# Four transformer layers in one kernel: the back half split into two chains with buffers of their own

**Profile.** One profiled execution on the slowest core, in us unless ns is written; L12 is line 12 of the kernel. 1 busy time (PEld: TensorE's weight loads), 2 busy tenths in 40 slices (PEclk: granted clock), 3 DMA queues, 4 the chain that ended last, 5 costly groups with the idle time before them and its releaser, 6 DMA issues.

```text
span 4620.9 us, 58737 instructions
## 1 busy us (share of the span) xinstructions
PE 4110.3 (89%) x22492; PEld 3339.5 (72%) x22492; DVE 2276.4 (49%) x5516; ACT 2078.1 (45%) x5255; POOL 566.5 (12%) x806
## 2 busy tenths in 40 slices
PE   6888999899989989999989999989998999999886
PEld 5677777777777777777777777777777777777774
DVE  3455445544445554546454455454455544454542
ACT  3444444444444444444444444444444444444422
POOL 0011111111111011111011111011111111110111
PEclk9999999999999999999999999999999999999987
DMA  4000000000000000000000000000000000000000
GB/s 167 12 4 14 14 14 10 11 7 14 14 14 10 10 8 14 14 10 14 10 8 14 14 10 13 5 14 14 14 10 12 6 14 14 14 10 10 5 10 6
DMA packets 33430, 69.56 MB, mean 15 GB/s; under 512 B 4192, under 2 KB 12384, under 8 KB 32384
## 3 DMA queue, kind: packets, MB, share of 16 engines
q1 hardware_dynamic: 33152, 65.81, 4.7%
HBM read 57.31 MB, written 8.49 MB: 14 GB/s over the span
## 4 chain that ended last, share of the span: by engine, by line
PE 70%; DVE 20%; ACT 6%; issue 2%; POOL 1%; DMA 0%; SPq 0%; DVEq 0%; POOLq 0%
PE ps_b L420 9%; PE ps_m L420 6%; PE ps_m L412 6%; PE ps_t L485 6%; PE ps_s L465 6%; PE ps_b L412 5%; PE ps_b L429 5%; PE ps_p L412 5%; PE ps_t L404 4%; PE ps_m L429 4%; DVE probs L1062 3%; PE ps_b L404 3%; PE ps_p L451 3%; PE ps_m L578 2%; DVE neg_max L1054 2%
## 5 line engine op out<-in xcount | busy, mean ns | idle before, releaser
L787 ACT ACTIVATE probs_t<-ps_t 128x512 f32<-128x512 f32 x512 | 306.1, 598 | 887.9 <-PE ps_t L404 887.9
L781 ACT ACTIVATE probs<-ps_s,neg_max 128x256 f32<-128x256 f32 x1024 | 476.8, 474 | 439.2 <-DVE neg_max L1054 438.7
L1054 DVE TENSOR_REDUCE neg_max<-ps_s 128x2 f32<-128x512 f32 x512 | 351.1, 686 | 471.3 <-PE ps_s L465 471.3
L451 PE MATMUL ps_p<-ha,w_wqkv 128*128 128x256 f32 x2048 | 489.3, 382 | 3.7 <-ACT ha L764 2.3
L1062 DVE TENSOR_SCALAR probs<-probs,row_rec 128x256 f32<-128x256 f32 x1024 | 461.3, 492 | 18.2
L451 PEld LDWEIGHTS ps_p<-ha,w_wqkv 128*128 128x128 f32 x2048 | 370.8, 191 | 47.5 <-ACT ha L764 2.9
L404 PE MATMUL ps_b<-masks,tmp_back 128*128 128x128 f32 x768 | 147.2, 323 | 258.8 <-DVE tmp_back L1031 159.6
L465 PE MATMUL ps_s<-qk 64*128 64x256 f32 x2048 | 313.7, 427 | 53.7 <-ACT qk L776 52.0
L465 PEld LDWEIGHTS ps_s<-qk 64*128 64x128 f32 x2048 | 194.3, 206 | 192.4 <-issue 105.1
L485 PE MATMUL ps_t<-probs_t,v 128*64 128x256 f32 x2048 | 329.3, 450 | 0.0
L404 PE MATMUL ps_t<-masks,probs 128*128 128x128 f32 x2048 | 322.2, 280 | 7.3 <-issue 2.5
(11 more groups left out here) (197 smaller groups left out, 7374.3 us busy)
## 6 DMA issues: line engine op xcount, KB each, us to landing
adj<-in_adj SPq DMA_DIRECT2D x32, 440.0 KB, 4.4
xa<-in_x SPq DMA_DIRECT2D x32, 256.0 KB, 2.7
mod_rows<-mod_rows_scratch SPq DMA_DIRECT2D x32, 256.0 KB, 3.7
out<-tmp_back SPq DMA_DIRECT2D x32, 256.0 KB, 2.1
w_w<-in_w SPq DMA_DIRECT2D x4, 1024.0 KB, 11.0
g_msa<-mod_rows_scratch SPq DMA_DIRECT2D x32, 128.0 KB, 2.9
cond_row<-in_cond SPq DMA_DIRECT2D x32, 128.0 KB, 3.4
tmp<-in_w_mod SPq DMA_DIRECT2D x13, 256.0 KB, 2.8
```

The source lines that it names most:

```text
L451: last = mm(bank_p[:, c, :], w["wqkv"][:, kk, c * INNER + k * P:c * INNER + k * P + P], ha[:, kk, :], start=(kk == 0), stop=(kk == 1))
L781: last = go(probs[:, hd % 2, tt, :], ps_s[:, hd % 2, tt * TOK:(tt + 1) * TOK], ACT.Exp, bias=neg_max[:, hd % 4, tt:tt + 1], accum_out=row_ ...
L787: go(probs_t[:, hd % 2], ps_t[:].rearrange("p (a b) -> p a b", a=2), ACT.Copy).then_inc(probs_copied, 1)
L1054: V.tensor_reduce(neg_max[:, hd % 4, :], ps_s[:, hd % 2, :].rearrange("p (a b) -> p a b", a=2), AX.X, ALU.max, negate=True).then_inc(max_r ...
```

**Old kernel.**

- time, median of 3: 4627.02 us (4624.61 to 4634.73)
- the profiled execution: 4622.96 us, span 4620.9 us
- TensorE (PE) busy: 4110.3 us, 89%
- weight loads (PEld) busy: 3339.5 us, 72%
- VectorE (DVE) busy: 2276.4 us, 49%
- ScalarE (ACT) busy: 2078.1 us, 45%
- GpSimd (POOL) busy: 566.5 us, 12%
- one pass in the middle, 1999.56 to 2136.95 us: 137.39 us, PE busy 125.58 us, granted clock 0.97
- chain that ended last: PE 70%, DVE 20%, ACT 6%

**Computes.**

```python
x = L0(x, cond)          # modulated LayerNorm, attention with 16 heads of 64, gated; MLP 256-1024-256 (GELU), gated
x = L1(x, cond, mask)    # graph attention, two directions over the first 20 tokens, 16 heads; x + relu(...)
# L2, linear attention
xn = layer_norm(x, norm_g, norm_b)
q = softmax(heads(xn @ Wq + bq), axis=-1); k = softmax(heads(xn @ Wk + bk), axis=1); v = heads(xn @ Wv + bv)
y = einsum('bnhd,bhdl->bnhl', q, einsum('bnhd,bnhl->bhdl', k, v))
x = x + cond * (silu(layer_norm(y) * (1 + scale) + shift) @ out_W + out_b)
# L3, the third layer after the first
h = film1(rmsnorm(x)); Q, K, V = h @ q_w + q_b, h @ k_w + k_b, h @ v_w + v_b
x = x + softmax(Q @ K.T * D ** -0.5) @ V @ proj_w + proj_b
x = x + gelu(film2(rmsnorm(x)) @ mlp_w1 + mlp_b1) @ mlp_w2 + mlp_b2
```

**Change tried.** Back is split into "lin" (the linear attention of sequence i-2) and "l3" (the first part of the third layer of sequence i-2, with "end" its rest, of sequence i-3). Each has semaphores, work tiles, statistics and a normalised input of its own; the two PSUM banks stay common. The order of steps changes: `stats1`, `z1`, `norm_t1`, `lin_k` and `lin_q` go from places 5 to 7 to places 1 to 3, ahead of the MLP of the third layer's rest; `o3` goes from place 16 to place 1 of the next pass and `proj3` to place 2; the two MLPs' second half goes from place 5 to place 6; `self_t` goes from 8 to 9. The residuals are added in place, the small copies of the modulation columns are dropped, and three products of a row on GpSimd have half the elements.

```diff
-    (1, "A"): (("end", "proj3"), ("mid", "attn_proj")),
-    (2, "A"): (("end", "z4"),),
-    (2, "C"): (("mid", "z0"), ("end", "norm_t4"), ("end", "xr6")),
-    (3, "C"): (("mid", "norm_t0"), ("mid", "xr2")),
-    (4, "C"): (("end", "up3_0"), ("mid", "up0"), ("end", "up3_1"), ("end", "down3_0"), ("mid", "up1"), ("mid", "down0"),
-               ("end", "down3_1"), ("mid", "down1")),
-    (5, "C"): (("end", "up3_2"), ("mid", "up2"), ("end", "up3_3"), ("end", "down3_2"), ("mid", "up3"), ("mid", "down2"),
-               ("end", "down3"), ("back", "stats1"), ("mid", "down")),
-    (6, "A"): (("back", "z1"),),
-    (6, "C"): (("back", "norm_t1"), ("mid", "x2_t"), ("back", "xr4")),
-    (7, "A"): (("back", "lin_q"), ("back", "lin_k")),
-    (7, "C"): (("mid", "self_feat"),),
-    (8, "A"): (("back", "lin_v"), ("back", "lin_k_t")),
-    (8, "C"): (("mid", "self_t"), ("back", "lin_q_t"), ("back", "lin_ctx")),
-    (9, "A"): (("mid", "gat_kvw"), ("mid", "gat_k")),
-    (9, "C"): (("back", "lin_y"),),
-    (10, "A"): (("back", "z2"),),
-    (10, "C"): (("back", "norm_t2"),),
+    (1, "A"): (("lin", "stats1"), ("lin", "z1"), ("end", "o3"), ("mid", "attn_proj")),
+    (1, "C"): (("lin", "norm_t1"),),
+    (2, "A"): (("end", "proj3"),),
+    (2, "C"): (("mid", "z0"), ("lin", "lin_k")),
+    (3, "A"): (("end", "z4"), ("lin", "lin_kexp")),
+    (3, "C"): (("mid", "norm_t0"), ("end", "norm_t4"), ("lin", "lin_q"), ("mid", "xr2"), ("end", "xr6")),
+    (4, "A"): (("end", "up3_0"), ("mid", "up0")),
+    (4, "C"): (("end", "up3_1"), ("end", "down3_0"), ("mid", "up1"), ("mid", "down0"), ("end", "down3_1"), ("mid", "down1")),
+    (5, "A"): (("lin", "lin_qexp"),),
+    (6, "A"): (("end", "up3_2"), ("mid", "up2")),
+    (6, "C"): (("end", "up3_3"), ("end", "down3_2"), ("mid", "up3"), ("mid", "down2"), ("end", "down3"), ("mid", "down")),
+    (7, "A"): (("lin", "lin_v"), ("lin", "lin_k_t"), ("lin", "xr4")),
+    (7, "C"): (("mid", "x2_t"),),
+    (8, "A"): (("lin", "lin_q_t"), ("lin", "lin_ctx")),
+    (8, "C"): (("mid", "self_feat"),),
+    (9, "A"): (("lin", "lin_y"),),
+    (9, "C"): (("mid", "self_t"),),
+    (10, "A"): (("mid", "gat_kvw"), ("mid", "gat_k"), ("lin", "z2")),
+    (10, "C"): (("lin", "norm_t2"),),
...
-    (15, "A"): (("mid", "gat_o0"), ("mid", "gat_e10"), ("back", "p3_n")),
-    (15, "C"): (("back", "p3_t"),),
-    (16, "A"): (("mid", "gat_e11"),),
-    (16, "C"): (("back", "o3"),),
+    (15, "A"): (("mid", "gat_o0"), ("mid", "gat_e10")),
+    (15, "C"): (("l3", "p3_n"),),
+    (16, "A"): (("mid", "gat_e11"), ("l3", "p3_t")),
...
-        resid_back = sb("resid_back", [P, TT, DIM])
-        h_back = sb("h_back", [P, DC, TOK])
-        tmp_back = sb("tmp_back", [P, 5, 2 * 256])
+        h_lin, h_l3 = sb("h_lin", [P, DC, TOK]), sb("h_l3", [P, DC, TOK])
+        tmp_lin, tmp_l3 = sb("tmp_lin", [P, 4, 2 * 256]), sb("tmp_l3", [P, 4, 2 * 256])
...
-                    tt_(x_back[:], x_back[:], resid_back[:], ALU.add).then_inc(dve_back, 1)
+                    tt_(x_back[:], x_back[:], x3[:], ALU.add).then_inc(dve_lin, 1)
...
                     def run():
-                        pe.wait_ge(act_back, A("norm_h4") if j == 0 else A(f"gelu3_{j - 1}"))
-                        return to_features(back(1), h_back, w["w1_3"], first=j * 256)
+                        pe.wait_ge(act_l3, A("norm_h4") if j == 0 else A(f"gelu3_{j - 1}"))
+                        if j == 0 and b + 1 < BATCH:
+                            pe.wait_ge(dve_lin, count_at(DVE_LIN, "lin_qb", b + 1))
+                        return to_features(back(1), h_l3, w["w1_3"], first=j * 256)
```

More of the change, by code:

```diff
@@ L122 @@
+    (10, "C"): (("lin", "norm_t2"),),
     (11, "A"): (("mid", "gat_q0"), ("mid", "gat_q1")),
[L123 to L126, removed]
+    (11, "C"): (("lin", "lin_out"),),
+    (12, "A"): (("l3", "z3"), ("mid", "gat_s0")),
+    (13, "A"): (("l3", "norm_t3"), ("mid", "gat_s1"), ("l3", "xr5")),
+    (13, "C"): (("l3", "q3"), ("l3", "k3")),
@@ L297, in later, with run_steps @@
             return not isinstance(i, int) or i > 0
-        def run_steps(place, position, mids, backs, ends):
-            parts = {"mid": mids, "back": backs, "end": ends}
+        def run_steps(place, position, parts):
             for part, name in STEPS.get((place, position), ()):
@@ L614, in lin_k_t @@
                 def lin_k_t():
-                    pe.wait_ge(act_back, A("lin_kexp"))
+                    if b > 0:
+                        pe.wait_ge(dve_l3, count_at(DVE_L3, "out", b - 1))
                     for c in range(DC):
                         for tt in range(TT):
-                            last = nc.tensor.transpose(back(0)[:, tt, c * P:(c + 1) * P], tile_b(2)[:, c, tt * P:(tt + 1) * P], ident)
+                            last = nc.tensor.transpose(back(0)[:, tt, c * P:(c + 1) * P], tile_lin(2)[:, c, tt * P:(tt + 1) * P], ident)
@@ L640, in lin_y @@
                     return last
                 def lin_out():
-                    pe.wait_ge(dve_back, D("silu2"))
-                    return to_tokens(back(1), tile_b(2), w["w_lo"])
+                    pe.wait_ge(dve_lin, D("silu2"))
+                    return to_tokens(back(1), tile_lin(2), w["w_lo"])
+                return {"norm_t1": norm_t(1), "lin_k": lin_k, "lin_q": lin_q, "lin_v": lin_v, "lin_k_t": lin_k_t,
+                        "lin_q_t": lin_q_t, "lin_ctx": lin_ctx, "lin_y": lin_y, "norm_t2": norm_t(2), "lin_out": lin_out}
@@ L646, in q3, with l3_steps, A, D @@
+            def l3_steps(b):
+                def A(n): return count_at(ACT_L3, n, b)
+                def D(n): return count_at(DVE_L3, n, b)
+                def norm_t(n):
+                    def run():
+                        pe.wait_ge(dve_l3, D(f"z{n}"))
+                        return turn(back(0), tile_l3(3))
+                    return run
                 def q3():
-                    pe.wait_ge(act_back, A("norm_h3"))
-                    return to_features(back(1), h_back, w["w_q3"])
+                    pe.wait_ge(act_l3, A("norm_h3"))
+                    return to_features(back(1), h_l3, w["w_q3"])
@@ L659, in s3 @@
                     for tt in range(TT):
                         for k in range(DC):
-                            last = mm(back(0)[:, tt, :], tile_b(0)[:, k, tt * P:(tt + 1) * P], tile_b(1)[:, k, :],
+                            last = mm(back(0)[:, tt, :], tile_l3(0)[:, k, tt * P:(tt + 1) * P], tile_l3(1)[:, k, :],
                                       start=(k == 0), stop=(k == 1))
@@ L688, in run @@
                     def run():
-                        pe.wait_ge(act_back, A(f"gelu3_{j}"))
+                        pe.wait_ge(act_l3, A(f"gelu3_{j}"))
                         return down_part(back(0), g_back[:, j % 2], w["w2_3"], j)
                     return run
-                return {"norm_t1": norm_t(1), "lin_q": lin_q, "lin_k": lin_k, "lin_v": lin_v, "lin_k_t": lin_k_t,
-                        "lin_q_t": lin_q_t, "lin_ctx": lin_ctx, "lin_y": lin_y, "norm_t2": norm_t(2), "lin_out": lin_out,
-                        "norm_t3": norm_t(3), "q3": q3, "k3": k3, "v3": v3, "s3": s3, "p3_t": p3_t, "o3": o3, "proj3": proj3,
+                return {"norm_t3": norm_t(3), "q3": q3, "k3": k3, "v3": v3, "s3": s3, "p3_t": p3_t, "o3": o3, "proj3": proj3,
                         "norm_t4": norm_t(4), "up3_0": up(0), "up3_1": up(1), "up3_2": up(2), "up3_3": up(3),
@@ L700, in body @@
                 mids = mid_steps(i - 1) if middle else {}
-                backs = back_steps(i - 2) if rear else {}
-                ends = back_steps(i - 3) if rear_end else {}
+                lins, l3s = (lin_steps(i - 2), l3_steps(i - 2)) if rear else ({}, {})
+                ends = l3_steps(i - 3) if rear_end else {}
                 def run_steps(place, position):
-                    parts = {"mid": mids, "back": backs, "end": ends}
                     for part, name in STEPS.get((place, position), ()):
-                        if name in mids and part == "mid":
+                        if part == "mid" and name in mids:
                             mids[name]().then_inc(pe_mid, 1)
-                        elif name in parts[part]:
-                            parts[part][name]().then_inc(pe_back, 1)
+                        if part == "lin" and name in lins:
+                            lins[name]().then_inc(pe_lin, 1)
+                        if part == "l3" and name in l3s:
+                            l3s[name]().then_inc(pe_l3, 1)
+                        if part == "end" and name in ends:
+                            ends[name]().then_inc(pe_l3, 1)
                 for hd in range(HEADS):
@@ L849, in mid_steps, with lin_steps, PE, D @@
                         "gat_e00": gat_exp1_ec00, "gat_e01": gat_ec(0, 1, 1), "gat_e10": gat_ec(1, 0, 1), "gat_e11": gat_ec(1, 1, 0)}
-            def back_steps(b):
-                def PE(n): return step_at(PE_BACK, n, b)
-                def D(n): return step_at(DVE_BACK, n, b)
```

(127 more changed lines are left out.)

375 lines of the change are left out of this document (179 added, 196 removed).

**Outcome.** New time over old: 0.9511, so faster.

The changed kernel takes 4403.32 us (median of 4, 4396.84 to 4406.21) against 4627.7 us (median of 4): a ratio of 0.9511, 95% interval 0.9495 to 0.9528, 224.4 us less.

A forecast was written before the change was run, and what follows sets the result against it. TensorE was taken to set the pace; about 12 us removed less 6.2 us added gave 5.8 us in each of 32 sequences, 185 us, so 4440 us, between 4360 and 4560; four new long waits would mean about 4750 us.

The forecast's parts named there:

- the removals credited: TensorE waits and slow matmuls the new order was to take away, together about 12 us per sequence.
- The net of 5.8 us per pass: Removals of 12 us less added waits of 6.2, in each of 32 sequences, 185 us.
- The linear attention's first normalisation moves under the output projection: Linear attention's head: its normalisation was to run under the 7 us output projection, removing a TensorE wait of 2.33 us.
- proj3 and z4 come behind the output projection, so VectorE's wait for it no longer stands between them: Third layer's tail: placed behind attention's output projection, it was to lose a wait of 2.34 us and its slow matmuls.
- Each GELU of the second half gets a projection between it and its use: Second MLP half: a projection was to cover TensorE's wait for the third layer's GELU, 1.7 us per sequence.
- z2 gets more work of TensorE ahead of its transpose: Linear attention's z2: more TensorE work ahead was to remove its transpose's wait of 2.53 us.
- The slow matmuls, 3 us per pass: Matmuls behind two long waits per sequence run slowly, 1.98 us in place of 1.08; estimated saving 3 us.
- The new waits, 5 to 6 us per pass: Added TensorE waits: kv_rep about 1.6 us, place 5 about 1, first GELU about 1, smaller ones 1.5, some slow matmuls.
- the first GELU: Scores' maxima behind the linear queries were to delay the exponentials and so this GELU: a new wait of about 1 us.
- the smaller three: New waits of the first up-projection, lin_q and norm_t2, 1.5 us together.
- The two waits that were to stay: TensorE's waits for q3's input and for the last qk copy, forecast to remain.
- The pass, "137.4 us": The middle sequence's time in the steady state, with TensorE busy about 125.5 us of it.

The follow-up runs named there:

- norm_t4 later: Kernel before with z4 moved from place 2 to 3 A, norm_t4 and xr6 from 2 C to 3 C behind norm_t0: 4623.13 us (0.9982).
- relief undone: Changed kernel with GpSimd's three row products at full size and VectorE's copies of the modulation columns restored, order and buffers as changed: 4420.88 us (0.9551).

**Why the prediction came out right, and where its reasons were wrong.**

The forecast was 4440 us, 4360 to 4560; measured were 4403.3. The forecast and its two parts, less waiting and faster matmuls, held, but three of the removals credited came about in another way than forecast, so that the total came out near is in part luck. The net of 5.8 us per pass was also taken from rounded parts: the terms of the removals add up to 12.5 us and not 12, and 6.2 us were set against them where the text had 5 to 6.

**The main cause**, as far as one move can be singled out, is the place of the MLPs' second half. In the changed kernel it stands behind the sixth head's probabilities and around that head's qk projection, so that ScalarE runs the exponentials of both heads that follow ahead of that half's GELUs and copies the projection in the middle of it (at 1993.05 us of a pass in which the MLP half runs from 1986.02 to 2003.06), and the next scores can start at once. With that half put back one place, and nothing else, the kernel took 4546.5 us: 143 of the 224 us were gone. There the copy waits for the exponentials, these for the maxima, and these on VectorE for the MLP's residual. Meanwhile TensorE runs out of work, a hole behind the MLP like the one behind the output projection: the scores wait 2.21 us and the second half's GELU 2.23 us, and the matmuls behind both run at a granted clock of 0.66 to 0.67. Not all of the 143 us is the place alone. In that run the exponential of the linear queries (0.62 us) stands ahead of the GELU's table load; the GELU's wait of 2.23 us had slow matmuls behind it in 26 of 27 passes counted, where in the kernel before the half in the same place waited 1.72 us, with none. That difference is about 60 us, an estimate from 0.51 us more of waiting and about 1.5 us of matmul time lost behind a wait with slow matmuls, in 32 passes. The half moved by itself in the kernel before was not run. That the new place could be taken only because the linear attention's head had left places 6 and 7, and that this needs buffers of its own, is argued from the order and was not run either. What the other moves give beside it, some 64 us (224.4 less 143.1 and 17.6), is not separated.

**"The linear attention's first normalisation moves under the output projection", credited with its 2.33 us.** Wrong by itself. In the trace of before, the qk copy that the next scores needed started at 2085.99 us, 0.25 us after that wait had ended at 2085.74: the transpose of the normalisation was only the first to stand in the hole.

```profile
2085.74 0.66 PE L404 MATMUL ps_b<-masks,tmp_back 128*128 128x128 f32 x4 [2.33 <-DVE tmp_back L1031]
```

```profile
2085.99 0.59 ACT L776 ACTIVATE qk<-ps_p 128x512 f32<-128x512 f32 x1
```

With the normalisation moved and the MLP half in its old place, the scores waited 2.21 us instead.

**"proj3 and z4 come behind the output projection, so VectorE's wait for it no longer stands between them", credited with 2.34 us and its slow matmuls.** The wait named was not what mattered. With z4, its transpose and the residual sum behind it moved behind the hole, and nothing else, the kernel before took 4623.1 us (0.9982) and the scores waited the same 2.34 us. What shortened the hole was proj3 itself: with the third layer's steps moved as in the change, in the old buffers, 1.73 us of matmuls went in, the wait fell to 0.62 us and the kernel took 4570.2 us. In the changed kernel lin_k's projection and norm_t1 go in as well, and no wait is left there.

**"Each GELU of the second half gets a projection between it and its use", credited with 1.7 us.** Wrong in its size: the second half's wait fell from 1.72 to 1.14 us only, 0.58 in place of 1.7. ScalarE loads the GELU table (1.28 us) only after the exponentials ahead of it, and the projection (1.73 us) does not cover that. With the 0.77 us that are new in the first half, the waits for this GELU went from 53.5 to 59.0 us. The table load has the duration that the Trainium skill's page "ScalarE: Activation LUTs" gives under "What ACT_TABLE_LOAD costs", 1283 ns; the trace agrees, with a mean of 1283 ns over the 63 loads ahead of GELUs of the third layer.

**"z2 gets more work of TensorE ahead of its transpose", credited with 2.53 us.** Right in its result: 0.18 us are left. Part of it was paid for: lin_y put earlier alone, in the kernel before, left 1.83 us, and in the changed kernel gat_kvw, ahead of that transpose, waits 1.18 us for kv_rep.

**The slow matmuls, 3 us per pass.** The size was right: busy time fell by 95.5 us, 3.0 us in each of 32 passes on the mean. The two waits meant, 2.34 and 2.53 us, had the low clock behind them (granted 0.5 to 0.7 on the mean of the next 4.2 us) in every pass counted of the kernel before, those between 350 and 4100 us, and both are gone. But the slow matmuls do not belong to particular waits. With the old buffers and the third layer's moves, lin_y put earlier took 23 us of idle time away and the busy time rose by 25, because the low clock now stood behind norm_t1's wait of 2.33 us in all 27 passes counted (13 without lin_y earlier, none in the kernel before) and behind q3's of 2.75 us in all 27 in place of 12. Nor does the number of long waits settle it: with norm_t4 later and lin_y earlier in the old buffers, 109 waits of 1.8 us and more in 27 passes went with 4048.3 us of busy time, and in the run just named 81 went with 4092.7. Busy time goes by how many waits have the low clock behind them: 81 before, 27 in the changed kernel. The Trainium skill's page "TensorE: Matmul & The Clock Gate", section "HAM oscillation — how this bites in real kernels", tells of a kernel that alternates between short stretches of matmuls and longer waits for DMA, in which the clock falls again at every wait, so that the cost is paid many times and not once. The trace agrees in that it recurs within a pass, with granted clocks of 0.60 behind the waits of 2.34 and 2.53 us before and 1.00 ahead of them, but not at each wait: behind the 2.33 us of norm_t1 in the same pass the clock was 1.00.

```profile
2039.66:2043.90 4.24, 4.24 (x20) 2.33 (x21) 4.20 (x5) 2.37 (x7) 3.91 (x4) 0.60 0.00 0
2085.00:2090.00 5.00, 4.26 (x32) 3.11 (x33) 3.75 (x7) 3.67 (x10) 2.55 (x2) 1.00 0.00 2
```

**The new waits, 5 to 6 us per pass.** About right: kv_rep 1.18 (forecast 1.6), place 5 0.73 (1.0), the first GELU 0.77 (1.0), the smaller three 0.78 + 0.44 + 0.18 = 1.40 (1.5): 4.1 in all, and 5.2 with the 1.14 of the second half's GELU, which had been credited as gone. The two waits that were to stay did: q3's 2.75 and 2.76 us, and 1.30 for the last qk copy.

**Left out:** the lighter GpSimd products and the dropped copies. With them undone the kernel took 4420.9 us, so they gave 17.6 us: idle time is 26.5 us shorter with them and busy time 8.5 us longer, where q3's wait had the low clock behind it in 27 of 28 passes in place of 12.

**The pass, "137.4 us", of which 125.5 busy,** was a stretch that is not one pass; from k3 to k3 it is 139.97 us with 126.73 busy. The sum did not use it. Net, 5.8 us per pass were forecast and 6.84 came (139.97 to 133.13).

**What to carry to other kernels.**

Before crediting a wait to a move, ask who would wait next: look in the trace when the next dependent copy or exponential ran, for the first instruction in a hole hides the later ones. A hole behind a large block (block's result, VectorE's residual, then in order behind it the maxima, exponentials and copies of the interleaved chain) is shortened by work of TensorE put into it, or by placing the block where the interleaved chain's next operand is already copied. Split the gain into idle and busy time of the bounding engine: here 124 us were waits and 95.5 us the same matmuls at a higher granted clock. Read what follows a wait over many passes before tying slow matmuls to it: one pass told another story than 27.

**What the runs showed of the hardware that was not expected.**

Waits of the same length are not followed by slow matmuls every time, and which are changes with the order of steps elsewhere in the pass. The table counts TensorE's waits of 1.8 us and more between 350 and 4100 us of each profiled execution (27 passes; 28 in the two kernels with 28 waits), and those behind which the granted clock was low: over the next 4.2 us it was either 0.5 to 0.7 or 1.0, with nothing between. Waits from 1.0 up to the longest below that, 1.72 us, had it behind them in none of these kernels.

| kernel | waits | low clock behind | TensorE busy, us |
|---|---|---|---|
| before | 108 | 81 | 4110.3 |
| before, norm_t4 later | 108 | 70 | 4102.5 |
| before, third layer's moves and lin_y earlier | 81 | 67 | 4092.7 |
| changed, MLPs' second half back in place 5 | 81 | 64 | 4082.8 |
| before, lin_y earlier | 109 | 61 | 4078.4 |
| before, third layer's moves | 81 | 52 | 4067.7 |
| before, norm_t4 later and lin_y earlier | 109 | 48 | 4048.3 |
| changed | 28 | 27 | 4014.8 |
| changed, relief undone | 28 | 12 | 4006.3 |

Busy time falls in step with the third column, by about 1.5 us for each such wait (an estimate: 95.5 us for 54 fewer in 27 of 32 passes). Even norm_t2's wait of 1.83 us, with lin_y earlier, had the low clock behind it in 13 of 27 passes. So a gain in idle time could be returned whole as busy time: 23 us less idle and 25 us more busy, when lin_y earlier was added to the third layer's moves. What decides which waits are followed by it is not shown.

VectorE's scaling of one head's probabilities, two instructions, took 2.18 us in the changed kernel, from 2090.80 to 2092.98 us, while GpSimd ran a row product and a residual sum from 2090.76 to 2092.84, and 0.62 us a head earlier. Over the whole kernel one such instruction takes 492 ns on the mean before, 470 with the changed order and the full row products, and 428 with the halved products as well.
